# Tiles 0 and 1 normalised ahead of the statistics of tiles 2 and 3, and chunks 0 and 1 in token halves

**Trace summary.** The page is one execution under the profiler, slowest core; times in us unless marked ns, Lnnn a source line. Parts: engine busy times, 40 slices in busy tenths (PEclk is TensorE's granted clock), DMA queues, the critical chain, the costliest instruction groups (busy, mean ns, idle before and its releaser), DMA issues.

```text
span 133.5 us, 2194 instructions; the slowest of 8 cores (132.5 to 133.5 us)
## 1 busy us (share of the span) xinstructions
PE 125.1 (94%) x794; PEld 110.7 (83%) x794; DVE 88.7 (66%) x227; ACT 72.6 (54%) x144; POOL 64.6 (48%) x75
## 2 busy tenths in 40 slices
PE   5969999999999999999997989999999899999990
PEld 5958885998888899779787778888999799999980
DVE  0388794884665867988896886867979167354321
ACT  4037999975889135055541284637376631977300
POOL 2222295329899859715326349303358002467510
PEclk9999999999999999999999999999999999999998
DMA  4899960000000000000000000000000000300022
GB/s 136 150 336 279 356 202 0 0 2 2 0 5 0 0 0 0 0 0 5 0 0 0 0 2 5 0 0 0 0 0 0 5 0 0 157 0 5 0 79 79
DMA packets 3033, 6.02 MB, mean 45 GB/s; under 512 B 592, under 2 KB 720, under 8 KB 3024
## 3 DMA queue, kind: packets, MB, share of 16 engines
q1 hardware_dynamic: 3024, 5.90, 14.5%
HBM read 4.85 MB, written 1.05 MB: 44 GB/s over the span
## 4 chain that ended last, share of the span: by engine, by line


## 5 line engine op out<-in xcount | busy, mean ns | idle before, releaser
L444 POOL TENSOR_TENSOR hid_lo<-hid,hid_hi 128x512 fp32r<-128x512 f32 (+1 forms) x28 | 29.2, 1060 | 22.7 <-ACT hid_hi L534 22.7
L667 DVE TENSOR_TENSOR hid<-gated,up_ps 128x512 f32<-128x512 f32 (+1 forms) x30 | 17.4, 580 | 11.8 <-PE up_ps L760 6.9
L432 POOL TENSOR_TENSOR rstd<-var_eps,minus_half 128x2 f32<-128x2 f32 x12 | 9.4, 785 | 30.4 <-DVE var_eps L627 30.4
L760 PE MATMUL gate_ps<-xt_hi,gate_up_hi 128*128 128x512 f32 (+1 forms) x62 | 17.0, 356 | 0.3 <-ACT xt_hi L513 0.3
L525 ACT ACTIVATE gated<-gate_ps 128x512 f32<-128x512 f32 (+1 forms) x24 | 11.7, 489 | 10.2 <-PE gate_ps L760 9.5
L760 PE MATMUL gate_ps<-xt_lo,gate_up_hi 128*128 128x512 f32 (+1 forms) x62 | 16.5, 347 | 0.0
L760 PE MATMUL up_ps<-xt_hi,gate_up_hi 128*128 128x512 f32 (+1 forms) x62 | 16.2, 342 | 0.0
L760 PE MATMUL up_ps<-xt_lo,gate_up_hi 128*128 128x512 f32 (+1 forms) x62 | 16.1, 342 | 0.0
L534 ACT ACTIVATE hid_hi<-hid 128x512 fp32r<-128x512 f32 (+1 forms) x30 | 15.8, 540 | 0.3 <-DVE hid L667 0.3
L621 DVE BATCH_NORM_STATS2 bn<-resid 128x6 f32<-128x256 f32 x24 | 9.0, 417 | 5.7 <-DMA resid<-x 5.5
L760 PEld LDWEIGHTS gate_ps<-xt_lo,gate_up_hi 128*128 128x128 f32 x62 | 10.6, 189 | 1.9 <-DVE xt_lo L650 0.4
(11 more groups left out here) (133 smaller groups left out, 337.9 us busy)
## 6 DMA issues: line engine op xcount, KB each, us to landing
gate_up_int<-gate_up SPq DMA_DIRECT2D x6, 256.0 KB, 7.0
resid<-x SPq DMA_DIRECT2D x4, 256.0 KB, 5.8
turned_qk<-down SPq DMA_DIRECT2D x1, 768.0 KB, 9.8
cross<-qkv SPq DMA_DIRECT2D x2, 256.0 KB, 10.0
rope_sb<-rope SPq DMA_DIRECT2D x1, 512.0 KB, 10.0
out<-resid SPq DMA_DIRECT2D x1, 512.0 KB, 2.6
out<-resid SPq DMA_DIRECT2D x2, 256.0 KB, 2.0
prob<-qkv SPq DMA_DIRECT2D x1, 256.0 KB, 10.4
```

The source lines that it names most:

```text
L432: nc.gpsimd.tensor_tensor(rstd[:, half], var_eps[:, half], minus_half[:], ALU.pow).then_inc(rstd_ready, 1)
L444: nc.gpsimd.tensor_tensor(hid_tile(hid_lo, m), hid[:, m % 3, tokens], hid_tile(hid_hi, m).bitcast(F32), ALU.subtract).then_inc(hid_lo_read ...
L667: nc.vector.tensor_tensor(hid[:, m % 3, tokens], gated[:, m % 2, tokens], up_ps[m % 2][:, tokens], ALU.mult).then_inc(hid_ready, 1)
L760: product = nc.tensor.matmul(out, lhs_t, rhs, start=(first and n == 0), stop=(last and n == len(terms) - 1))
```

**Timings so far.**

| | before |
|---|---|
| time, median of 3 runs | 135.07 us (134.93 to 135.34) |
| the profiled execution's own time | 135.39 us |
| its span (slowest core; all cores 132.5 to 133.5) | 133.5 us |
| busy: PE / PEld / DVE / ACT / POOL | 94% / 83% / 66% / 54% / 48% |
| granted TensorE clock in 1.6 to 30 us | 1.00 in each stretch |
| PE busy in 7 to 8 us, 8 to 9 us | 0.02, 0.84 us |
| ACT busy in 18 to 24 us | 6.00 us |
| first 28 warm transposes, their weight loads together | 1.60 to 6.77 us (0.19 each) |
| the 4 later ones | 0.47 us (0.12 each) |

**Computes.**

```python
x = L0_attn_x                                                     # [16, 512, 256]
x = x + 0.5 * _L0_ffn_ref(_layernorm(x), w_gate, w_up, w_down)
x = x + _L0_attn_ref(_layernorm(x), wq_w, wq_b, wk_w, wk_b, wv_w, wv_b)
x = x + 0.5 * _L0_ffn_ref(_layernorm(x), w_gate, w_up, w_down)

def _L0_ffn_ref(x, w_gate, w_up, w_down):     # int32 weights, each / 127; 768 hidden
    gate = jnp.einsum('bsd,hd->bsh', x, wg)
    up = jnp.einsum('bsd,hd->bsh', x, wu)
    return jnp.einsum('bsh,dh->bsd', jax.nn.silu(gate) * up, wd)
# _L0_attn_ref: one head of 256 with biases and rotary position, softmax over 512 keys
```

**Modification.** TensorE runs 18 warm transposes instead of 28 at first and 8 instead of 4 behind the first norm turn. Chunks 0 and 1 become four parts, in the order chunk 0 left, chunk 1 left, chunk 0 right, chunk 1 right, with the transposes of the right half between the first two. A part does its hi products for gate and up, then its lo products for both. VectorE normalises the left half ahead of the statistics of the right half, and does norm_lo 0 0 ahead of normalise 0 1, statistics 1 0 ahead of norm_lo 0 1, and normalise 1 0 ahead of hidden 0. ScalarE rounds the left half ahead of the conversion of weight 0, and converts weight 1 ahead of rounding the right half and weight 2 ahead of silu 0. From there on all lists are as before.

```diff
@@ -97,7 +97,7 @@
 PLAN = steps_of("""
-    warm 28, norm 0 0, warm 4, norm 0 1, chunk 0, chunk 1, norm 1 0, chunk 2, chunk 3, chunk 4, norm 1 1, chunk 5, chunk 6, down 0 0,
+    warm 18, norm 0 0, warm 8, part 0 0, norm 0 1, part 1 0, part 0 1, part 1 1, norm 1 0, chunk 2, chunk 3, chunk 4, norm 1 1, chunk 5, chunk 6, down 0 0,
...
@@ -154,37 +154,37 @@
 STEPS = {
     "scalar": steps_of("""
-    gate_up_weight_hi 0, norm_hi 0 0, norm_hi 0 1, gate_up_weight_hi 1, silu 0, gate_up_weight_hi 2, silu 1,
+    norm_hi 0 0, gate_up_weight_hi 0, gate_up_weight_hi 1, norm_hi 0 1, gate_up_weight_hi 2, silu 0, silu 1,
     hidden_hi 0, gate_up_weight_hi 3, norm_hi 1 0, silu 2, hidden_hi 1, gate_up_weight_hi 4, silu 3, hidden_hi 2,
...
     "vector": steps_of("""
-    statistics 0 0, statistics 0 1, normalise_early 0 0, normalise_early 0 1, norm_lo 0 0, norm_lo 0 1,
-    statistics 1 0, hidden 0, normalise_early 1 0, hidden 1, statistics 1 1, hidden 2, norm_lo 1 0,
+    statistics 0 0, normalise_early 0 0, statistics 0 1, norm_lo 0 0, normalise_early 0 1, statistics 1 0,
+    norm_lo 0 1, normalise_early 1 0, hidden 0, hidden 1, statistics 1 1, hidden 2, norm_lo 1 0, normalise_early 1 1,
...
@@ -807,49 +807,51 @@
                     if halves[-1] == halves_of(m)[-1]:
                         last.then_inc(ready, 1)
 
+                SIDES = ((GATE, gate_ps, gate_ready), (UP, up_ps, up_ready))
+
+                def weights_of(m):
+
+                    if run == 0 and m < CHUNKS:
+                        wait(gate_up_ready, m + 1, CHUNKS)
+
+                def part(m, half):
+
+                    tokens = tokens_of((half,))
+                    weights_of(m)
+                    for w, ps, ready in SIDES:
+                        wait(turned_hi, TURNS["norm", 0, half] + 1, len(TURNS))
+                        products(ps[m][:, tokens], with_hi(m, w, 0, tokens), last=False)
+                    for w, ps, ready in SIDES:
+                        with_lo(m, w, ps, ready, (half,))
+
                 def chunk(m):
-                    stream, h = stream_of(m), hidden_of(m)
-                    n = NORM_OF_STREAM[stream]
-
-                    parts = [(half,) for half in (0, 1)] if m == 0 else [halves_of(m)]
-                    if run == 0 and 0 < m < CHUNKS:
-                        wait(gate_up_ready, m + 1, CHUNKS)
-
-                        if m > 1:
+                    stream, h, halves = stream_of(m), hidden_of(m), halves_of(m)
+                    n, tokens = NORM_OF_STREAM[stream], tokens_of(halves)
+                    weights_of(m)
+                    if run == 0 and 2 < m < CHUNKS:
+
+                        known(*gated_done(m - 2))
+                    for w, ps, ready in SIDES:
+                        if h == 0 and w == GATE:
+                            if m == FULL_STEPS + CHUNKS:
+
+                                wait(*gated_done(m - 2))
+                                known(turned_hi, TURNS["norm", n, halves[-1]] + 1, len(TURNS))
+                            wait(turned_hi, TURNS["norm", n, halves[-1]] + 1, len(TURNS))
+
                             known(*gated_done(m - 2))
-                    sides = ((GATE, gate_ps, gate_ready), (UP, up_ps, up_ready))
-                    for halves in parts:
-                        tokens = tokens_of(halves)
-                        for w, ps, ready in sides:
-                            if h == 0 and w == GATE:
-                                if m == FULL_STEPS + CHUNKS:
-
-                                    wait(*gated_done(m - 2))
-                                    known(turned_hi, TURNS["norm", n, halves[-1]] + 1, len(TURNS))
-                                wait(turned_hi, TURNS["norm", n, halves[-1]] + 1, len(TURNS))
-                                if m > 0:
-
-                                    known(*gated_done(m - 2))
-                                    reuse_known = earlier_in_bank(("chunk", m), f"gate{m % 2}", OUTS)
-                                    known(out_taken, reuse_known, len(OUTS))
-                            if m == 2 * CHUNKS + 1:
-
-                                wait(qk_taken, 4 * BATCHES, 4 * BATCHES)
-                                known(*gated_done(m - 2))
-                                known(hid_ready, m - 1, CHUNK_STEPS)
-                            if halves == parts[0]:
-
-                                if m > 1:
-                                    wait(*(gated_done(m - 2) if w == GATE else (hid_ready, m - 1, CHUNK_STEPS)))
-                                if h < 2:
-                                    reuse(out_taken, earlier_in_bank(("chunk", m), f"{('gate', 'up')[w]}{m % 2}", OUTS), len(OUTS))
-                            products(ps[m % 2][:, tokens], with_hi(h, w, n, tokens), last=False)
-                            if m > 0:
-                                with_lo(m, w, ps, ready, halves)
-                        if m == 0:
-
-                            for w, ps, ready in sides:
-                                with_lo(m, w, ps, ready, halves)
+                            known(out_taken, earlier_in_bank(("chunk", m), f"gate{m % 2}", OUTS), len(OUTS))
+                        if m == 2 * CHUNKS + 1:
+
+                            wait(qk_taken, 4 * BATCHES, 4 * BATCHES)
+                            known(*gated_done(m - 2))
+                            known(hid_ready, m - 1, CHUNK_STEPS)
+
+                        wait(*(gated_done(m - 2) if w == GATE else (hid_ready, m - 1, CHUNK_STEPS)))
+                        if h < 2:
+                            reuse(out_taken, earlier_in_bank(("chunk", m), f"{('gate', 'up')[w]}{m % 2}", OUTS), len(OUTS))
+                        products(ps[m % 2][:, tokens], with_hi(h, w, n, tokens), last=False)
+                        with_lo(m, w, ps, ready, halves)
 
                 def down_part(stream, t, h):
                     hi, lo = (part[stream % 2][:, h, t * P:(t + 1) * P] for part in (hid_hi, hid_lo))
@@ -963,7 +965,7 @@
                 if run:
 
                     pe.wait_ge(weight_lo_ready, 2)
-                does = {"warm": warm, "norm": norm_turn, "chunk": chunk, "down": down, "project": project, "values": values, "score": score,
+                does = {"warm": warm, "norm": norm_turn, "part": part, "chunk": chunk, "down": down, "project": project, "values": values, "score": score,
                         "prob": prob_turn, "weigh": weigh, "flag": flag}
                 for kind, *at in PLAN:
                     does[kind](*at)
```

More of the change, by code:

```diff
@@ L156 @@
     "scalar": steps_of("""
-    gate_up_weight_hi 0, norm_hi 0 0, norm_hi 0 1, gate_up_weight_hi 1, silu 0, gate_up_weight_hi 2, silu 1,
+    norm_hi 0 0, gate_up_weight_hi 0, gate_up_weight_hi 1, norm_hi 0 1, gate_up_weight_hi 2, silu 0, silu 1,
     hidden_hi 0, gate_up_weight_hi 3, norm_hi 1 0, silu 2, hidden_hi 1, gate_up_weight_hi 4, silu 3, hidden_hi 2,
-    gate_up_weight_hi 5, down_weight_hi 0, silu 4, down_weight_hi 1, qkv_weight_hi 0, down_weight_hi 2,
-    hidden_hi 3, norm_hi 1 1, silu 5, hidden_hi 4, weight_check 0, hidden_hi 5, silu 6, weight_check 1,
@@ L161 @@
[L161 to L165, removed]
@@ L166 @@
-    rotated_hi 1 1, tanh 13, hidden_hi 12, exponent 1 0, tanh 14, hidden_hi 13, tanh 15, exponent 1 1, tanh 16,
-    prob_hi 1 0, hidden_hi 14, tanh 17, prob_hi 1 1, hidden_hi 15, hidden_hi 16, exponent 1 2, hidden_hi 17,
-    prob_hi 1 2, exponent 1 3, silu_table, normalise 5 0, prob_hi 1 3, norm_hi 5 0, silu 18, silu 19, normalise 5 1, silu 20,
+    gate_up_weight_hi 5, down_weight_hi 0, silu 4, down_weight_hi 1, qkv_weight_hi 0, down_weight_hi 2, hidden_hi 3,
+    norm_hi 1 1, silu 5, hidden_hi 4, weight_check 0, hidden_hi 5, silu 6, weight_check 1, qkv_weight_hi 1,
@@ new lines @@
+    weight_check 2, qkv_weight_hi 2, hidden_hi 6, silu 7, normalise 2 0, norm_hi 2 0, hidden_hi 7, silu 8,
+    normalise 2 1, silu 9, hidden_hi 8, norm_hi 2 1, silu 10, weight_check 3, hidden_hi 9, silu 11, weight_check 4,
+    hidden_hi 10, hidden_hi 11, exp_table, rotated_hi 0 0, values_hi 0, rotated_hi 0 1, norm_hi 3 0, exponent 0 0,
+    prob_hi 0 0, exponent 0 1, prob_hi 0 1, exponent 0 2, norm_hi 3 1, exponent 0 3, prob_hi 0 2, normalise 4 0,
+    prob_hi 0 3, norm_hi 4 0, normalise 4 1, rotated_hi 1 0, norm_hi 4 1, values_hi 1, tanh 12, rotated_hi 1 1,
@@ L169 @@
+    tanh 13, hidden_hi 12, exponent 1 0, tanh 14, hidden_hi 13, tanh 15, exponent 1 1, tanh 16, prob_hi 1 0,
+    hidden_hi 14, tanh 17, prob_hi 1 1, hidden_hi 15, hidden_hi 16, exponent 1 2, hidden_hi 17, prob_hi 1 2,
+    exponent 1 3, silu_table, normalise 5 0, prob_hi 1 3, norm_hi 5 0, silu 18, silu 19, normalise 5 1, silu 20,
     hidden_hi 18, silu 21, hidden_hi 19, norm_hi 5 1, silu 22, hidden_hi 20, silu 23, hidden_hi 21, hidden_hi 22,
-    silu 24, hidden_hi 23, silu 25, silu 26, hidden_hi 24, hidden_hi 25, silu 27, hidden_hi 26, silu 28,
@@ L171 @@
-    hidden_hi 27, silu 29, hidden_hi 28, hidden_hi 29
```

(20 more changed lines are left out.)

**After the run.** About level: a run takes 0.5% more time than it did.

The kernel became slower: 135.80 us median of 14 runs (134.85 to 136.17) against 135.01 us (134.49 to 135.34) for before, ratio 1.005 with a 95% interval of 1.0028 to 1.0071. The forecast was 134.4 us, between 133.9 and 135.1. In what follows, ratios, counts of runs and core spans over several runs leave out three runs that took over 1.5% longer than the fastest of the same kernel.

The account below looks back on a forecast made before the run. The change acts in the first 14 us; behind chunk 6 TensorE sets the pace. TensorE's lead of 1.0 us less 0.3 before chunk 6 leaves 0.7: 135.07 - 0.7 = 134.4 us, range 133.9 to 135.1.

Parts of the forecast that it names:

- The first product from 9.68 to 8.1.: Start of chunk 0 on TensorE: its left half runs at about 8.1 to 9.0 us instead of 9.68 to 10.8.
- The right half's dates don't move.: Right half of the first batch: its transposes stay near 9.2 us and its xt_lo still ends at 11.28.
- TensorE is some 1.0 us ahead there: End of chunk 1 right, before the transposes of x1 left: 12.66 us instead of about 13.61 to 13.73.
- 0.3 of the lead lost ahead of chunk 6, 0.7 carried to the end.: Chunk 6 waits longer for ScalarE's xt_hi, costing 0.3 of the 1.0 us; TensorE then keeps 0.7 to the end.
- The way in which it ends on the other side.: Warm-up: 18 transposes instead of 28 leave TensorE slow, first products cost double, 135.9 us; chance of slower 0.10.

**Why the prediction was wrong.**

**The main cause.** The lead at the first product was small, and all of it was used up ahead of chunk 2 (the first chunk behind the four parts). From its first product to chunk 2 TensorE took 4.46 us on each of the eight cores of before, without a pause; after the change it took 4.95 to 5.51 us on the seven cores that ran at the full rate. The transposes of the right half, which on core 0 of before ran at 7.27 us, in TensorE's wait ahead of its first product (8.76), now stand behind the first part and take 0.35 us there. So chunk 2 began at a median of 13.33 us before and 13.34 after, and what follows took 119.4 to 119.8 us in both. That the kernel became slower comes from the slowest of the eight cores, which is what the time measures (the median core span was 132.95 us for before and 133.0 after): in the profiled executions its chunk 2 began at 14.13 us before and 14.51 after, and the core after was one on which TensorE worked at half speed until 10.5 us. The shorter warm-up alone, in the kernel before, gave 136.41 us, ratio 1.0061 (1.0024 to 1.0098). Of the 14 timed runs of after, nine had a core at 133.9 us or more and took 135.76 to 136.17 us; the five others took 134.85 to 135.50, so without such a core there is no gain either on the 135.01 us of before.

**"The first product from 9.68 to 8.1."** The date after was right, 8.05 to 8.34 us on seven cores. The step failed by the date that it started from. The rows that it was read from were those of core 2, the slowest, where the right half's x landed only at 6.6 us, so that VectorE took up the left half at 7.70. On five of the eight cores the left half was already normalised at 5.5 to 5.8 us, and on six the first product came at 8.65 to 8.93. The lead was about 0.6 us, where 1.6 had been counted.

**"The right half's dates don't move."** They didn't move against core 2: the forecast had the transposes near 9.2 and the end of xt_lo at 11.28, and the medians after are 9.3 and 11.4 us. But they moved on the others: over the eight cores of before the medians were 8.4 and 10.4. On core 0 its statistics went from 4.71 to 6.40 (VectorE now waits 0.83 us for rstd, a wait which those statistics used to fill), its transposes from 7.27 to 9.24, and the end of its xt_lo from 10.03 to 11.32.

**"TensorE is some 1.0 us ahead there"**, at the transposes of the left half of batch 1 ("x1 left"), by 12.66 against 13.61 to 13.73. This is the step that failed: their median was 12.97 us before and 12.97 after, a lead of nothing. On core 0 the lead of 0.58 us at the first product was paid back by the transposes of the right half, which now stand between the first two parts (9.24 to 9.59, 0.35), and by the difference in the wait for xt_lo (about 0.3): chunk 2 at 13.27 instead of 13.22. The halves have a price of their own. The kernel before with the halves alone took 136.46 us, ratio 1.0066, since chunk 0 is complete later and VectorE's hidden 0 (the product of gate and up for chunk 0) and what stands behind it wait for it: TensorE then stood idle for 0.54 us for the normalised left half of batch 1. In the change this is avoided by normalising that half ahead of hidden 0: with VectorE's old list put back, and the new order on TensorE and ScalarE, the ratios were 1.0097 with 28 and 4 warm transposes and 1.0124 with 18 and 8.

**"0.3 of the lead lost ahead of chunk 6, 0.7 carried to the end."** There was nothing to carry. From chunk 2 to chunk 6 every core took 8.3 us before and 8.4 after, though none was ahead: the wait for xt_hi before chunk 6 grew from 0.3 to 0.4 us. What a real lead would lose in the new order isn't shown. In the old order, with the shorter warm-up alone, two undisturbed cores began chunk 2 at 12.76 and 12.87 us, took 8.3 us to chunk 6 as well, and had spans of 132.3 us: they lost nothing there.

**The way in which it ends on the other side.** It was named, that 18 warm transposes leave TensorE slow, with 135.9 us, and that is near what was measured, 135.80. Its chance was put too low, and that the number is so near is partly luck: one core in eight was slow and not all, and the lead which the other cores were to have wasn't there. In the three profiled kernels that begin with 18, four of 24 cores stayed slow until 10.5 to 11.0 us, and a fifth fell back to the 1.2 GHz level at 11.6 us after 1.7 us of idleness; in the five that begin with 24 or 28, none of 40 was slow beyond 7.7 us. The Trainium skill, TensorE: Matmul & The Clock Gate, section "What's actually happening", says that the chip's observation of the engine runs freely, so that the point of the transition shifts from run to run. By that rule a warm-up that just suffices on one core fails on another. The traces agree: with 28 warm transposes the loads became fast between 4.6 and 7.6 us on the eight cores of before, and with 18 between 4.4 and 7.4 us on seven cores of after and at 10.5 us on the eighth.

**The two parts hang together.** The changed order with the old 28 and 4 warm transposes had no core with a late start in its profile, but its ratio was 1.0025 (1.0008 to 1.0042): its first norm turn starts at 6.45 to 7.03 us instead of 5.93 to 6.37, its first product comes only 0.1 us ahead of that of before, and the median core span rises from 132.95 to 133.4 us. With 24 and 8 the ratio was 1.0027 and the median span 133.3. An early left half needs a short warm-up, and with the short one some cores start late; none of the three warm-ups that were tried made the changed order faster than before.

**What stays open.** The 1.005 of after isn't divided exactly into the two costs, since the intervals of 1.005 and 1.0025 meet, and only one of the nine runs with a core at 133.9 us or more was profiled. Such a core doesn't prove a late start of TensorE: the changed order with 24 and 8 had one in six of its ten runs, with 28 and 4 in three of seven, and before in 6 of 33 runs beside the experiments. Why one core stays slow isn't settled either: its pause behind the 18 warm transposes, 0.6 us, lay within the 0.2 to 1.1 us of the others. The statistics of the left half of batch 1 now stand ahead of the right half's xt_lo. On core 4 they waited 1.02 us for x of batch 1, which put that xt_lo at 11.14 although its xt_hi was done at 10.55, and TensorE stood idle for 0.54 us; on core 2 the same cost 0.47 us. This was read from the trace and not tried alone, nor was a kernel run in which the transposes of the right half stay ahead of the first part.

**What to carry to other kernels.**

On several cores, read the rows of all of them before a sum is made from the slowest: its lateness may be that core's luck with a transfer (here 6.6 us against 4.5 to 5.9 on the others), and a change that cures it can leave the ordinary core where it was. When an engine's list is reordered, ask which wait the moved work used to fill. When two chunks are split into interleaved halves, the first one is complete later, and what hangs on it must be moved behind other work. A longer warm-up left no core with a late start in the profiles here, but it also put off the first real work, and neither length gained anything (135.80 us with 18, 135.78 with 24, 135.64 with 28).

**What the runs showed of the hardware.**

- The rate of TensorE at the start wasn't in the granted clock of the profile. On core 7 of after the stretches 5.7 to 8.0 and 8.0 to 10.5 us have a granted clock of 1.00 while the loads take 0.215 us each, twice the 0.11 of the same transposes on core 0. The length of one load tells it. Windows of core 7 (length of the stretch, busy time of PE, PEld, DVE, ACT and POOL, granted clock, DMA share, GB/s):

```profile
5.70:8.00 2.30, 1.70 (x9) 1.66 (x9) 1.80 (x8) 0.54 (x2) 0.38 (x2) 1.00 0.97 312
8.00:10.50 2.50, 2.50 (x14) 2.50 (x13) 2.40 (x9) 1.10 (x3) 0.42 (x1) 1.00 1.03 282
```

- With 18 warm transposes and the old order, core 4 was fast, idle from 8.3 to 10.0 us, fast again until 11.6 and only then at a granted clock of 0.53 until 15.2 us. A gap of 1.7 us was followed by a fall of the clock, 1.6 us after work had been taken up again. That the gap was its cause is argued, not shown: on core 7 of the same execution TensorE was idle for 1.83 us (until 7.55), ahead of its first norm turn, and its loads were fast from there on. From its first product to chunk 2 core 4 took 6.01 us (10.04 to 16.05), where core 3 of the same execution took 4.46 (8.41 to 12.87): 1.55 us.
